# Second mixture's experts with their products in turns, and the first attention's masked keys by ScalarE

## What was changed

In the first attention, ScalarE writes the projected keys twice, each time multiplied by a 0/1 mask per row (scale and bias come from columns), in place of 8 DMAs per tile that copied queries and keys into zeroed buffers. The second product of scores takes the masked keys as weights and 128 columns of queries, 16 matmuls a tile where 8 of 256 columns stood.

In the second mixture, VectorE adds the shared expert's result straight to the residual, GpSimd adds the bias and issues both halves of the scatter within the shared expert's block. The experts' loops over pairs are written out. In round e TensorE does the up chunks of expert e+1, the down tiles of expert e and the transposes of expert e+2 in turns. ScalarE rounds the gelu's result, VectorE does all subtractions of weights, and GpSimd issues only gathers there. Buffers of transposed tokens and rounded results are doubled; four buffers of results take the place of two. The normed tokens use the memory of the context.

```diff
+        q = [sb(f"a0_q{i}", [P, 2, P], F32, c) for i in range(NQK)]
+        km = [sb(f"a0_km{i}", [P, 2, 2, P], F32, c) for i in range(NQK)]
+        bkm, mask = sb("a0_bkm", [P, KD, 2], F32, c), sb("a0_mask", [P, 2], F32, c)
...
-                def mask(i):
-                    b = i % NQK
-                    if i == 0:
-                        sp.wait_ge(s["zeroed"], 1)
-                    sp.wait_ge(s["qk_out"], i + 1)
-                    at_least(sp, s["st_done"], 2 * (i - NQK) + 2)
-                    for par in range(2):
-                        for r in range(NG):
-                            own = slice(32 * r + HD * par, 32 * r + HD * (par + 1))
-                            sp.dma_start(qkm[b][own, par, :, :, :], qk[b][own, :, :, :]).then_inc(masked[b], 16)
-
                 for t in range(-1, NB + 3):
-                    if there(t + 1):
-                        mask(t + 1)
...
-                for b in range(NQK):
-                    pool.memset(qkm[b][:], 0.0)
...
-                    at_least(act, masked[i % NQK], i // NQK * 128)
-                    for w, scale in ((0, 0.25), (1, 1.0)):
-                        for m in range(2):
-                            ins = act.activation(qk[i % NQK][:, w, m, :], psQ[:, w, m, :], ACT.Identity, bias=bqk[:, w, m:m + 1], scale=scale)
+                    for m in range(2):
+                        act.activation(q[i % NQK][:, m, :], psQ[:, 0, m, :], ACT.Identity, bias=bqk[:, 0, m:m + 1], scale=0.25)
+                    for m in range(2):
+                        for par in range(2):
+                            ins = act.activation(km[i % NQK][:, m, par, :], psQ[:, 1, m, :], ACT.Identity, bias=bkm[:, m, par:par + 1],
+                                                 scale=mask[:, par:par + 1])
                     ins.then_inc(s["qk_out"], 1)
...
+                for m in range(KD):
+                    dve.tensor_scalar(bkm[:, m, :], mask[:], bqk[:, 1, m:m + 1], None, ALU.mult)
...
                 def scores(i, ph):
                     b = i % NQK
                     if ph == 0:
-                        pe.wait_ge(masked[b], (i // NQK + 1) * 128)
+                        pe.wait_ge(s["qk_out"], i + 1)
                     at_least(pe, s["max_done"], 2 * i + ph)
                     for m in range(2):
                         for r in (2 * ph, 2 * ph + 1):
-                            ins = pe.matmul(psS[r % 2][:, 2 * m:2 * m + 2, :], qk[b][rows(r), 0, m, :], qkm[b][rows(r), :, 1, m, :],
+                            ins = pe.matmul(psS[r % 2][:, 2 * m:2 * m + 2, :], q[b][rows(r), m, :], km[b][rows(r), m, :, :],
                                             start=True, stop=True)
...
-                    for m in range(2):
+                    for g in range(NG):
                         for r in (2 * ph, 2 * ph + 1):
-                            pe.matmul(psT[r % 2][:, 2 * m:2 * m + 2, :], qk[b][rows(r), 1, m, :], qkm[b][rows(r), :, 0, m, :],
-                                      start=(m == 0), stop=False, skip_group_check=True)
+                            pe.matmul(psT[r % 2][:, g, :], km[b][rows(r), g // 2, g % 2, :], q[b][rows(r), g // 2, :],
+                                      start=(g == 0), stop=False, skip_group_check=True)
...
-        n_sb = sb("m1_n", [P, NB, D], F32, c)
-        sh = sb("m1_shared", [P, NB, D], F32, c)
+        n_sb = ctx_sb
+        y1_sb = sb("m1_y1", [P, NB, D], F32, c)
...
                 pl["on_pool"](pool)
-
+                for i in range(NB):
+                    pool.tensor_tensor(x_sb[:, i, :], x_sb[:, i, :], b2s[:], ALU.add).then_inc(s["biased"], 1)
                 pool.wait_ge(zeroed, 32)
-                pool.wait_ge(pl["placed"][0], 1)
-                scatter(pool, NB, into[0], n_sb, xg, scattered[0])
+                for n in range(2):
+                    pool.wait_ge(pl["placed"][n], 1)
+                    scatter(pool, NB, into[n], n_sb, xg, scattered[n])
...
-                def keep(i, j):
-                    act.wait_ge(s["down"], i * 2 + j + 1)
-                    act.activation(sh[:, 2 * i + j, :], psY[j][:], ACT.Copy, scale=gates[:, 3:4]).then_inc(s["kept"], 1)
-
-                for i in range(PAIRS + 1):
+                for i in range(PAIRS):
                     for q in range(NQ):
-                        if i < PAIRS:
-                            gelu(i, q)
-                        if i > 0 and q == 1:
-                            keep(i - 1, 0)
-                    if i > 0:
-                        keep(i - 1, 1)
+                        gelu(i, q)
...
+                def keep(i, j):
+                    n = 2 * i + j
+                    dve.wait_ge(s["down"], n + 1)
+                    dve.wait_ge(s["biased"], n + 1)
+                    dve.scalar_tensor_tensor(out=x_sb[:, n, :], in0=psY[j][:], scalar=gates[:, 3:4], in1=x_sb[:, n, :],
+                                             op0=ALU.mult, op1=ALU.add).then_inc(s["kept"], 1)
...
+                        if i > 0 and r in (1, 2):
+                            keep(i - 1, r - 1)
+                for j in range(2):
+                    keep(PAIRS - 1, j)
...
+    NC, NG, NY = 2 * KF, 4, 4
...
+        xT = [[sb(f"x1_xT{n}{i}", [P, KD, CAP], F32R, c) for n in ("hi", "lo")] for i in range(2)]
+        g = [sb(f"x1_g{i}", [P, HALF], F32, c) for i in range(NG)]
+        gs = [[sb(f"x1_g{n}{i}", [P, KF, CAP], F32R, c) for n in ("hi", "lo")] for i in range(2)]
+        y = [sb(f"x1_y{i}", [P, D], F32, c) for i in range(NY)]
         psX = [ps(f"x1_psX{i}", [P, KD, P], F32, c) for i in range(2)]
...
+        TURNS = [("u", 0), ("u", 1), ("x", 0), ("d", 0), ("u", 2), ("x", 1), ("d", 1), ("u", 3), ("u", 4), ("x", 2), ("d", 2),
+                 ("u", 5), ("x", 3), ("d", 3), ("u", 6), ("u", 7), ("x", 4), ("d", 4)]
+        FIRST = [("u", m) for m in range(NC)] + [("x", t) for t in range(NT)]
+        turns = lambda e: FIRST if e < 0 else TURNS
+        assert sorted(TURNS) == sorted([("u", m) for m in range(NC)] + [(k, t) for k in "xd" for t in range(NT)])
+        there = lambda e: 0 <= e < NE
...
+                load_w1(0)
+                load_w1(1)
+                load_w2(0)
...
+                load_w2(1)
+                load_w1(2)
...
+                load_x(0)
                 sp.wait_ge(scattered[1], NB * 16)
+                load_x(1)
+                load_x(2)
+                for e in range(NE):
+                    if there(e + 3):
+                        load_x(e + 3)
+                        load_w1(e + 3)
+                    if there(e + 2):
+                        load_w2(e + 2)
...
+                def up(e, m):
+                    f, half = chunk(m)
+                    if m == 0:
+                        pe.wait_ge(s["w1_lo"], e + 1)
+                    if f == 0:
+                        pe.wait_ge(s["xt_lo"], e * NT + -(-(half + 1) * HALF // P))
+                    at_least(pe, s["gelu"], e * NC + m - NG + 1)
+                    rows = slice(half * HALF, (half + 1) * HALF)
+                    for n, (a, (x, y_)) in enumerate([(a, xy) for a in range(KD) for xy in PARTS3]):
+                        ins = pe.matmul(psH[m % NG][:], w1[e % 2][x][:, a, f * P:(f + 1) * P], xT[e % 2][y_][:, a, rows],
+                                        start=(n == 0), stop=(n == 3 * KD - 1))
+                    ins.then_inc(s["up"], 1)
+
+                def down(e, t):
+                    n = e * NT + t
                     if t == 0:
+                        pe.wait_ge(s["w2_lo"], e + 1)
+                    pe.wait_ge(s["g_lo"], e * NC + (KF if (t + 1) * P <= HALF else NC))
+                    at_least(pe, s["y_done"], n - 1)
+                    for k, (f, (x, y_)) in enumerate([(f, xy) for f in range(KF) for xy in PARTS3]):
+                        ins = pe.matmul(psY[n % 2][:], gs[e % 2][x][:, f, t * P:(t + 1) * P], w2[e % 2][y_][:, f, :],
+                                        start=(k == 0), stop=(k == 3 * KF - 1))
...
+                for e in range(-1, NE):
+                    for kind, n in turns(e):
+                        if kind == "u" and there(e + 1):
+                            up(e + 1, n)
+                        elif kind == "x" and there(e + 2):
+                            turn(e + 2, n)
+                        elif kind == "d" and there(e):
+                            down(e, n)
 
...
+                def gelu(e, m):
+                    n, (f, half) = e * NC + m, chunk(m)
+                    act.wait_ge(s["up"], n + 1)
+                    at_least(act, s["g_lo"], n - NG + 1)
+                    act.activation(g[n % NG][:], psH[m % NG][:], ACT.Gelu, bias=b1[:, e, f:f + 1]).then_inc(s["gelu"], 1)
+
+                def round_g(e, m):
+                    n, (f, half) = e * NC + m, chunk(m)
+                    act.wait_ge(s["gelu"], n + 1)
+                    at_least(act, s["down"], (e - 1) * NT)
```

(236 more changed lines are left out.)

86 lines of the change are left out of this document (35 added, 51 removed).

## The computation

```python
x = x + tanh(g_xattn[0]) * L0_xattn(layernorm(x), ctx)   # 16 heads of 16: softmax(q k^T / 4) v, per batch of 128 tokens
x = x + tanh(g_ffn[0]) * L0_ffn(layernorm(x))            # ternary weights, shared expert and best of 8
x = x + tanh(g_xattn[1]) * L1_xattn(ctx, layernorm(x))   # 8 heads of 128
x = x + tanh(g_ffn[1]) * L1_ffn(layernorm(x))
# L1_ffn, for xf (2048, 256):
#   the 2 best of 8 experts per token; each expert keeps its 640 heaviest tokens (capacity)
#   h  = gelu(xe @ fc1_w.T + fc1_b)      (8, 640, 512)
#   oe = h @ fc2_w.T + fc2_b             (8, 640, 256), weighted and added to its tokens
#   sh = gelu(xf @ sh1_w.T + sh1_b) @ sh2_w.T + sh2_b    a shared expert, for every token
#   result: sh + y
```

## The kernel as it stood

| | before |
|---|---|
| device time, median of 3 (lowest to highest) | 1257.28 us (1256.63 to 1260.2) |
| profiled execution: time, span | 1258.95 us, 1257.2 us |
| PE busy | 1017.2 us (81%) |
| PEld busy | 932.0 us (74%) |
| DVE busy | 842.0 us (67%) |
| ACT busy | 576.0 us (46%) |
| POOL busy | 314.6 us (25%) |
| mean granted clock of TensorE | 0.885 of full speed |

### Its profile

One profiled execution on the slowest core, in us unless ns is written; L12 is line 12 of the kernel. 1 busy time (PEld: TensorE's weight loads), 2 busy tenths in 40 slices (PEclk: granted clock), 3 DMA queues, 4 the chain that ended last, 5 costly groups with the idle time before them and its releaser, 6 DMA issues. The chain is left out here.

```text
span 1257.2 us, 23672 instructions
## 1 busy us (share of the span) xinstructions
PE 1017.2 (81%) x8162; PEld 932.0 (74%) x8162; DVE 842.0 (67%) x2073; ACT 576.0 (46%) x1369; POOL 314.6 (25%) x354
## 2 busy tenths in 40 slices
PE   3798999876889468999999999997369972887870
PEld 2677878666768347999999999997269972887870
DVE  6666676676688676777767777664568743777773
ACT  2345555343578425555555555552234532342410
POOL 5322433224540611010010010100110057243445
PEclk9898999856899668999999999999559995898995
DMA  7152222001142520000000000000600028242237
GB/s 234 51 158 59 67 74 57 22 1 51 59 168 81 135 67 1 1 1 2 1 1 2 1 2 1 1 1 1 197 1 1 2 72 259 85 143 84 88 90 153
DMA packets 71577, 77.76 MB, mean 62 GB/s; under 512 B 16816, under 2 KB 61104, under 8 KB 71088
## 3 DMA queue, kind: packets, MB, share of 16 engines
q1 hardware_dynamic: 65744, 63.52, 16.4%
q0 software_dynamic: 4608, 12.59, 3.7%
q10 hardware_dynamic: 1120, 0.27, 0.2%
HBM read 46.20 MB, written 25.95 MB: 57 GB/s over the span
## 5 line engine op out<-in xcount | busy, mean ns | idle before, releaser
L309 POOL TENSOR_SCALAR t_neg<-t_raw,t_nthr 128x256 bf16<-128x256 f32 (+1 forms) x54 | 60.6, 1137 | 129.7 <-DVE t_nthr L493 129.7
L1586 POOL TENSOR_TENSOR a_toklo<-a_kv,a_tokhi 128x512 fp32r<-128x512 f32 x16 | 22.1, 1379 | 240.4 <-ACT a_tokhi L1532 240.4
L1497 PE MATMUL a_psY<-a_nwhi,a_uhi 128*128 128x256 f32 x256 | 73.4, 287 | 5.0 <-DVE a_ulo L1642 5.0
L453 DVE TENSOR_REDUCE a_nmax<-a_psS 128x4 f32<-128x512 f32 x64 | 41.1, 684 | 51.2 <-PE a_psS L581 51.1
L1642 DVE TENSOR_TENSOR a_ulo<-a_psU,a_uhi 128x512 fp32r<-128x512 f32 x64 | 44.1, 690 | 42.5 <-ACT a_uhi L1559 42.5
L1614 DVE SCALAR_TENSOR_TENSOR a_klo<-a_psK,a_bk,a_khi 128x512 fp32r<-128x512 f32 x64 | 47.9, 749 | 36.5 <-ACT a_khi L1537 36.5
L1480 PE MATMUL a_psU<-a_pThi,a_tokhi 128*128 128x256 f32 x256 | 72.2, 282 | 0.0
L1480 PE MATMUL a_psU<-a_pThi,a_toklo 128*128 128x256 f32 x256 | 72.2, 282 | 0.0
L1480 PE MATMUL a_psU<-a_pTlo,a_tokhi 128*128 128x256 f32 x256 | 72.1, 282 | 0.0
L1497 PE MATMUL a_psY<-a_nwlo,a_uhi 128*128 128x256 f32 x256 | 71.8, 280 | 0.0
L1497 PE MATMUL a_psY<-a_nwhi,a_ulo 128*128 128x256 f32 x256 | 71.7, 280 | 0.0
(11 more groups left out here) (390 smaller groups left out, 3858.4 us busy)
## 6 DMA issues: line engine op xcount, KB each, us to landing
t_raw<-in_L_ffn_expert_w SPq DMA_DIRECT2D x16, 512.0 KB, 3.7
x_raw<-in_fc_T SPq DMA_DIRECT2D x16, 512.0 KB, 4.9
m_sorted<-m_zeros SPq DMA_DIRECT2D x1, 5120.0 KB, 16.6
x_xin<-m_sorted SPq DMA_DIRECT2D x8, 640.0 KB, 6.3
m_expert_out<-x_y SPq DMA_DIRECT2D x40, 128.0 KB, 1.7
a_qkm<-a_qk SPq DMA_DIRECT2D x128, 32.0 KB, 2.0
m_sorted<-m_zeros SPq DMA_DIRECT2D x1, 3072.0 KB, 12.1
e_xin<-m_sorted SPq DMA_DIRECT2D x24, 128.0 KB, 2.2
```

Source lines behind the costliest of these rows:

```text
L309: ins = pool.tensor_scalar(neg[:, own], raw[h % NRAW][:, own], nthr[h % 2][:, n:n + 1], None, ALU.is_lt)
L453: ins = dve.tensor_reduce(nmax[:, r, :], psS[r % 2][:], AX.X, ALU.max, negate=True)
L1497: ins = pe.matmul(psY[:, b, :], u[ch % 2][x][:, f, hh * P:(hh + 1) * P], nw[y][:, f, 2 * j + hh, :], start=first, stop=last, skip_group_ch ...
```

## A guess before measuring

The prediction took TensorE to be slowed by its order in the last experts. From 1257 us it took 17 (experts less late block) and 10 (attention), added 2 (scatter delay): 1232 us, range 1215 to 1248.

## On the chip

The edit cost 1.0% of the run time.

The changed kernel takes 1271.18 us (median of 9 runs, 1270.21 to 1275.85), the kernel before 1259.1 us in the same series (10 runs, 1256.63 to 1262.96). The ratio is 1.0101, 95% interval 1.0086 to 1.0116: slower by 1%, clear of the noise, where about 2% faster was forecast. The spans of the two profiled executions differ by 13.8 us (1271.0 against 1257.2), and four marks cut them into five stretches. The first products of a stage are read from the products by tile, the scatters and gathers from the timeline of GpSimd.

A forecast was written before the change was run, and what follows sets the result against it.

The forecast's parts named there:

- The step that failed: Second mixture's shared expert: the shared products' sums on VectorE and GpSimd's additions may delay the scatters by 2 us.
- Attention: First attention: of TensorE's 19.0 us waiting for masked copies, 15 come back, extra weight loads cost 5; 10 us won.
- the 15 us that were feared: First attention: in the named way to slower, the extra weight loads cost 15 us.
- The late block: Second mixture's experts' block: with all 32 scatters ahead it opens about 1055, not 1035; first up product at 1074.
- The experts: Second mixture's experts: turns fill TensorE's holes, 15.3 us a round, 118 us from first up product to expert 6 stored.
- The end: Behind the second mixture's experts: the 48 us of gathers and sums stay.
- The strongest way to slower: Rounds held by VectorE or ScalarE at 18.5 us, late block costs 20, attention's weight loads 15: about 1265 us; slower 0.04.

## Review

### Why the prediction was wrong

**The main cause.** The sums of the shared expert's products were moved from ScalarE to VectorE, into a list where they stand behind steps of the search for the experts' thresholds, and the last ones behind steps that rank and place the tokens. In seven of the eight waits such a step waits for a tally (a product that adds up a count over all rows) that TensorE makes right ahead of the very down product that needs the sum. With both lists run in order, TensorE waited 32.8 us in 8 waits, and the stretch from the first shared up product to the first scatter grew from 77.7 to 119.0 us. With the sums moved ahead of the search steps, and nothing else changed, the kernel took 1236.13 us instead of 1271.18; with the move to VectorE put alone into the kernel before, that one went from 1260.79 to 1304.44 us. In the stretch itself that is 38.1 us one way (119.0 to 80.9) and 38.3 us the other (77.7 to 116.0). So the place in the list costs about 38 us, and the added work some 3 us (80.9 us with the sums moved ahead, 77.7 before).

That VectorE works off its list strictly in order, and that TensorE's matmuls keep their order too, is also what the Trainium skill says ("PSUM — Partial Sum Buffer", section "Engine vs sequencer instructions"). The trace agrees: VectorE began the sum at 969.60, behind a count step that a tally of 966.41 had released, though the product to be summed was long done: its last matmul started ahead of a tally at 951.17.

**The step that failed.** The prediction put the shared expert's stage at 2 us more ("may delay the scatters by 2 us"), with no row behind the figure. It priced the sums as a little added work and did not ask what stands ahead of them in VectorE's list and whom it waits for. The stretch grew by 41.3 us. Seven of the eight waits, 24.7 us, fall before the first scatter. In the 3.4 us behind each of the seven TensorE ran at a granted clock of 0.50 to 0.58 (the rows of one stand below), which loses about 1.6 us; for seven waits that is an estimated 11 us. With the 3 us of work this makes 39 us.

**Attention: right in kind, too small.** 10 us were forecast from the masked copies' waits. The second mixture was reached 17.5 us earlier, and 16.0 us of that was there at the last output product of the first attention (233.4 against 249.4). The waits for the copies, 22.4 us in the first 260 us of the kernel before, gave way to 6.6 us for the maxima and 1.3 us for the masked keys; TensorE was then busy 139.6 of the 140 us from 60 to 200, against 133.3. Waits of TensorE in the first 260 us, before and after:

```profile
PE a_psS L581 <- DMA a_qkm<-a_qk: 22.4, 9, 6.8
```

```profile
PE a_psS L575 <- DVE a_nmax L447: 6.6, 1, 6.6
PE a_psS L575 <- ACT a_km L338: 1.3, 1, 1.3
```

The clock is a part that the forecast had no term for: in the three windows of 20 us from 60 to 120 the granted clock was 0.91, 0.93 and 0.90 before and 1.00 after, an estimated 5 us. Two of these windows, before and after (columns: stretch, us, busy PE, PEld, DVE, ACT, POOL, then granted clock):

```profile
80.00:100.00 20.00, 17.12 (x184) 13.47 (x181) 13.88 (x33) 9.05 (x24) 7.61 (x9) 0.93 0.73 230
100.00:120.00 20.00, 20.00 (x229) 16.84 (x231) 11.71 (x28) 9.60 (x25) 5.79 (x7) 0.90 0.17 44
```

```profile
80.00:100.00 20.00, 19.93 (x312) 16.92 (x310) 13.43 (x29) 13.19 (x35) 7.17 (x9) 1.00 0.13 41
100.00:120.00 20.00, 19.93 (x241) 16.44 (x238) 14.28 (x36) 11.42 (x32) 8.87 (x10) 1.00 0.18 55
```

What the doubled weight loads cost is not separated; a gain of 16 us leaves no room for the 15 us that were feared. This part was not run alone, so its share is read from the traces: the last output product came at 233.4 to 234.5 in the three traces with the new attention, at 249.4 and 253.4 in the two with the old one.

**The late block: right in kind, 11 us forecast (first up product at 1074 in place of 1063.4), 15.2 us measured.** The shared expert's block cannot end before GpSimd has issued all 32 scatters, and the experts' loads start only behind that (last scatter at 1076.18, first load at 1080.50). From first scatter to the experts' first up product the time went from 51.7 to 66.9 us. With the second half of the scatter issued in the experts' block again (and the sums ahead of the search), this stretch was 48.9 us and the kernel took 1218.13 us, 18 us less than with the sums moved alone.

**The experts: right.** Forecast were 118 us from the first up product to the first gather, where the kernel before took 145.9 us; measured were 122.5. A round took 15.2 us (15.3 was forecast): the gelus of the experts' first chunks start at 1116.77 for the second expert and at 1208.10 for the eighth, six rounds later. The 4.5 us too few lie ahead of these rounds and behind them. The end stayed as it was, 46.1 us against 47.9.

The sum in these five terms was -10 + 2 + 11 - 28 + 0 = -25 us; measured were -17.5 + 41.3 + 15.2 - 23.4 - 1.8 = +13.8 us. Without the failed step the forecast would have come close, in part by luck: with the sums moved ahead the kernel took 1236.13 us, 4 us above the 1232 forecast, because 5 us more from attention made up for 5 of the 9 us less from the late block and the experts. The strongest way to slower that was named (rounds held by VectorE or ScalarE, a late block, costly weight loads) did not happen as a whole; its terms also add up to about 1270 us, not to the 1265 stated. The wait that did cost the time was not on the list. What stays open is how exactly the clock, the work and the waits divide the shared stage's loss, since the clock's part is an estimate from windows behind the waits.

### What to carry to other kernels

When an operation goes to another engine, look at its new place in that engine's list, not at the engine's busy share: write down what stands ahead of it, what that waits for, and whether that wait is fed by the engine that will wait for the moved operation. Two engines that each look half idle and each wait for the other are the sign in the profile; here, moving the operation ahead of the step it does not need took 35 us away with no instruction added. And work put ahead of a block's end, even on an idle engine, delays what the next block could have started: here by 18 us.

### What the runs showed of the hardware

A wait of TensorE cost more than its length here, because its products ran at a lower clock behind it. Windows of the changed kernel around one wait (columns: stretch, us, busy PE, PEld, DVE, ACT, POOL, then granted clock):

```profile
966.80:970.20 3.40, 0.00 (x0) 0.01 (x1) 3.10 (x9) 1.83 (x5) 0.00 (x0) 1.00 0.00 0
970.50:973.80 3.30, 3.30 (x18) 3.30 (x17) 0.00 (x0) 0.73 (x2) 0.00 (x0) 0.51 0.00 0
974.00:974.60 0.60, 0.60 (x7) 0.60 (x7) 0.00 (x0) 0.00 (x0) 0.00 (x0) 1.00 0.00 0
```

TensorE did nothing for 3.4 us, and its next products ran at a granted clock of 0.51, about 1.2 of 2.4 GHz, before the clock was back at 1.00. Two of them show it on the timeline, 0.21 us apart, and two later ones 0.12 us apart:

```profile
970.73 0.41 PE L1894 MATMUL s_psY<-m_ws2hi,s_ghi 128*128 128x256 f32 x1
970.94 0.41 PE L1894 MATMUL s_psY<-m_ws2lo,s_ghi 128*128 128x256 f32 x1
...
974.18 0.28 PE L1894 MATMUL s_psY<-m_ws2hi,s_glo 128*128 128x256 f32 x1
974.30 0.28 PE L1894 MATMUL s_psY<-m_ws2hi,s_ghi 128*128 128x256 f32 x1
```

VectorE's subtractions became faster when GpSimd's were taken away. Timelines of GpSimd and of VectorE of the kernel before, at the start of an expert:

```profile
1105.91 2.49 POOL L2296 TENSOR_TENSOR x_w2lo<-x_raw,x_w2hi 128x1024 fp32r<-128x1024 f32 x1
```

```profile
1106.17 2.57 DVE L2342 TENSOR_TENSOR x_glo<-x_g,x_ghi 128x320 fp32r<-128x320 f32 x1
...
1112.67 0.49 DVE L2342 TENSOR_TENSOR x_glo<-x_g,x_ghi 128x320 fp32r<-128x320 f32 x1
```

VectorE's subtraction of a chunk took 2.57 us beside GpSimd's subtraction of weights and 0.49 us where GpSimd was idle; over the experts its mean went from 817 ns before to 492 ns after, though this part was not run alone. VectorE's groups over the experts, before and after:

```profile
L2342 DVE TENSOR_TENSOR x_glo<-x_g,x_ghi 128x320 fp32r<-128x320 f32 x58 | 47.4, 817 | 2.0
```

```profile
L2318 DVE TENSOR_TENSOR x_glo<-x_g,x_ghi 128x320 fp32r<-128x320 f32 x64 | 30.7, 492 | 48.3 <-ACT x_ghi L2273 48.3
```

The Trainium skill ("SBUF — State Buffer", section "SBUF: two separate sides") says that the two engines share a port pair that one instruction holds to its end; the trace agrees, since VectorE's subtraction ended at 1108.74, just behind GpSimd's at 1108.40.
